# A decoder layer on one core: value products in three steps of two bank halves, a ring of twelve heads, context on 128 partitions, and new orders of steps

## The edit

The six value steps become three: "self0" and "self1" with eight heads each and "cross" with all eight pairs. Each writes two halves of the bank, and one copy of 512 columns takes both out. The ring of exponentials has three groups of four heads in place of two. The context, `wck` and `wcv` lie on 128 partitions, of which the upper 64 are set to zero once. Several tiles share storage (`y` is `y_s`, the scratch of row 0 lies in two tiles), `X2BUF` falls from 3 to 2, and all five lists of steps are new; among the lags, kv goes from -3 to -4, project.k from 0 to 1, attend.19 and the second half of the value steps from 3 to 4. The lists of ScalarE, VectorE and GpSimd are left out here.

```diff
...
 NEG = -1e9
 NBUF = 3
 X1BUF = 4
-X2BUF = 3
+X2BUF = 2
 XBUF = 8
 CBUF = 4
 GROUP = 4
...
 BELOW = -1e-30
 
 SP_ORDER = [
-    "-2:start.kv0 2:parts_in -2:row0_in -5:start.row0 -6:load_x -2:start.later -2:spread 8:store 3:shift_in",
-    "-1:load_ctx 1:parts_out",
+    "0:load_ctx 1:parts_out 1:parts_in -4:row0_in 2:shift_in -8:load_x -8:start.row0 -4:spread -6:start.kv0",
+    "-36:start.later 7:store",
 ]
 PE_ORDER = [
-    "5:up.0 4:pv.self3 2:early.1 3:attend.0 2:late.1 -34:start.c 3:attend.1 4:tail.self0 -43:start.u 3:attend.2",
-    "0:ctxt 5:up.1 2:late.2 3:attend.3 2:early.2 3:attend.4 0:out 4:tail.cross 3:attend.5 -4:r0.probs_t 2:late.3",
-    "3:attend.6 2:early.3 3:attend.7 -4:r0.mix -3:start.bp 4:tail.self1 -75:start.q0 3:attend.8 2:late.4",
-    "3:attend.9 2:early.4 3:pv.self0 -4:r0.mix_t 3:attend.10 3:attend.11 1:project.v 4:tail.y 2:late.5 2:early.5",
-    "3:attend.12 4:tail.proj 3:attend.13 5:up.2 -3:kv 2:early.6 3:attend.14 2:late.6 3:attend.15 -68:start.kv0",
-    "3:pv.self1 0:x1t -6:r0.scores 3:attend.16 2:early.7 3:pv.cross0 3:attend.17 2:late.7 0:project.q -3:q 5:down",
-    "3:attend.18 3:attend.19 0:project.k 2:shift_t -4:r0.ctx 3:pv.self2 4:x2t 1:early.0 1:late.0 3:pv.cross1",
+    "-4:r0.ctx -6:r0.scores -5:r0.probs_t 5:up.0 4:attend.19 4:pv.self1 1:project.k 3:shift_t 2:early.0",
+    "4:pv.cross 5:up.1 -22:start.c -62:start.kv0 2:late.0 4:tail.self0 1:project.v 3:attend.0 2:early.1",
+    "3:attend.1 -1:ctxt 4:tail.cross 3:attend.2 2:late.1 3:attend.3 2:early.2 3:attend.4 4:tail.self1 3:attend.5",
+    "5:up.2 2:early.3 3:attend.6 2:late.2 -25:start.u 3:attend.7 -3:q 4:tail.y 3:attend.8 2:early.4 3:attend.9",
+    "2:late.3 4:tail.proj 3:attend.10 -1:out 3:attend.11 -5:r0.mix 2:early.5 2:late.4 3:attend.12 -4:kv 5:down",
+    "3:attend.13 2:late.5 2:early.6 -75:start.q0 3:attend.14 3:pv.self0 0:x1t 3:attend.15 2:late.6 -5:r0.mix_t",
+    "3:attend.16 -4:start.bp 4:x2t 0:project.q 3:attend.17 2:early.7 3:attend.18 2:late.7",
 ]
...
-PV_UNITS = ["self0", "cross0", "self1", "self2", "self3", "cross1"]
+PV_UNITS = ["self0", "self1", "cross"]
 
 BANKS = {
     "l": ["kv", "q", "ctxt", "r0.scores", "r0.probs_t", "r0.mix", "r0.mix_t", "r0.ctx"],
...
     QC = 2 * S
     COLS = QC + S + SC
     BIAS = 5 * E
-    PADS = 12
+    PADS = 15
 
     parts_dram = nc.dram_tensor("parts_dram", [P, TERMS, COLS], bf16).ap()
     kv0_dram = nc.dram_tensor("kv0_dram", [B, 2 * E], f32).ap()
...
 
         w1_sb = sb("w1_sb", [P, 4, E])
         w2_sb = sb("w2_sb", [P, 5, E])
-        wk_rows_sb = sb("wk_rows_sb", [P, E])
-        wck_sb = sb("wck_sb", [CC, E])
-        wcv_sb = sb("wcv_sb", [CC, E])
+        wck_sb = sb("wck_sb", [P, E])
+        wcv_sb = sb("wcv_sb", [P, E])
         wgu_sb = sb("wgu_sb", [P, 2 * HID])
         wd_sb = sb("wd_sb", [P, 3, E])
         cols = sb("cols", [P, 9])
...
 
         x_sb = sb("x_sb", [P, XBUF, NT, E])
         xt_sb = sb("xt_sb", [P, XBUF, S])
-        ctxt_sb = sb("ctxt_sb", [CC, CBUF, 2 * SC])
+        ctxt_sb = sb("ctxt_sb", [P, CBUF, 2 * SC])
         kv_win = sb("kv_win", [P, KVBUF, SLOTS, 2 * E])
         q_sb = sb("q_sb", [P, NT, E])
         prod = sb("prod", [P, NT, CAND, H, D + 1])
...
         u_sb = sb("u_sb", [P, B, HPAD])
         c_sb = sb("c_sb", [P, B // GROUP])
         r0s = sb("r0s", [P, S])
-        r0g = sb("r0g", [P, S])
         r0exp = sb("r0exp", [P, S])
         r0max = sb("r0max", [P, 1])
         r0sum = sb("r0sum", [P, 1])
         r0rec = sb("r0rec", [P, 1])
-        r0probs_t = sb("r0probs_t", [P, NT, P])
-        r0mix = sb("r0mix", [P, E])
-        r0mix_t = sb("r0mix_t", [P, P])
-        r0pick = sb("r0pick", [P, GROUP, HPAD])
         r0ctx = sb("r0ctx", [P, GROUP])
         ctx0 = sb("ctx0", [P, B])
 
...
         shift_t = sb("shift_t", [P, P], bf16)
 
 
-        RING, CRING = 8, 4
-        p_self = sb("p_self", [P, RING, 3 * P])
+        GROUPS, CRING = 3, 4
+        p_self = sb("p_self", [P, 4 * GROUPS, 3 * P])
         p_cross = sb("p_cross", [P, CRING, 2, S])
         y_t = sb("y_t", [P, 6, S])
 
...
         rec_c = sb("rec_c", [P, NT * PAIRS, 2])
         y_s = sb("y_s", [P, NT, E])
         y_c = sb("y_c", [P, NT * PAIRS, 2 * D])
-        y = sb("y", [P, NT, E])
+        y = y_s
         yt = sb("yt", [P, S])
         res2 = sb("res2", [P, NT, E])
         x2 = sb("x2", [P, X2BUF, NT, E])
...
         wd_int = hid[:, :, :].rearrange("p c t -> p (c t)")[:, 0:3 * E].bitcast(i32)
         q0_heads = y_t[:, 0:2, :].rearrange("p g q -> p (g q)").rearrange("p (b h) -> p b h", h=HPAD)
         kv0 = yt[0:B, :]
+        wk_rows_sb = y_s[:, 0, :]
+        r0g = r0exp[:, :]
+        r0probs_t = r0s[:, :].rearrange("p (t r) -> p t r", t=NT)
+        r0mix_t = r0s[:, 0:P]
+        r0mix = r0exp[:, 0:E]
+        r0pick = r0mix[:, :].rearrange("p (b h) -> p b h", h=HPAD)
         bias_f32, bias_rest = full[:, 0:BIAS], rest[:, 0:BIAS]
         bias_parts = parts[:, :, 0:BIAS]
         cand_bias = prod2[:, 0, :, :, :].rearrange("p h d c -> p (h d c)")[:, 0:CAND * NT * H]
 
+
+        def slot(k, h):
+
+            return (4 * k + h // 4) % GROUPS * 4 + h % 4
 
         def none_slot(tile):
 
...
                 last.then_inc(s_filled[u % 2], 1)
 
             def pv(k, unit):
-                g, b = int(unit[-1]), k % NBUF
+                b = k % NBUF
                 if turn(f"pv.{unit}", k):
                     pe.wait_ge(v_emptied, turn(f"pv.{unit}", k))
                 pe.wait_ge(p_emptied, got("project.v", k))
-                if unit.startswith("self"):
-                    pe.wait_ge(masked, H * k + 4 * g + 4)
-                    for j in range(4):
-                        h = 4 * g + j
-                        mm(bank_v[32 * j:32 * j + D + 1, 0:S], v_sb[:, b, 0, h, :], p_self[:, h % RING, 0:S], start=True,
-                           stop=False)
-                    for j in range(4):
-                        h = 4 * g + j
-                        last = mm(bank_v[32 * j:32 * j + D + 1, P:2 * P], v_sb[:, b, 1, h, :], p_self[:, h % RING, S:S + P],
-                                  start=False, stop=True)
+                if unit == "cross":
+                    for u in (4, 9, 14, 19):
+                        pe.wait_ge(s_emptied[u % 2], got(f"attend.{u}", k))
+                    for g in range(2):
+                        for j in range(4):
+                            pr = 4 * g + j
+                            last = mm(bank_v[32 * j:32 * j + 2 * (D + 1), g * S:(g + 1) * S], vc_sb[:, b, pr, :],
+                                      p_cross[:, pr // 2, pr % 2, :], start=True, stop=True)
                 else:
-                    for u in (10 * g + 4, 10 * g + 9):
-                        pe.wait_ge(s_emptied[u % 2], got(f"attend.{u}", k))
-                    for j in range(4):
-                        pr = 4 * g + j
-                        last = mm(bank_v[32 * j:32 * j + 2 * (D + 1), 0:S], vc_sb[:, b, pr, :],
-                                  p_cross[:, (pr // 2) % CRING, pr % 2, :], start=True, stop=True)
+                    i = int(unit[-1])
+                    pe.wait_ge(masked, H * k + 8 * i + 8)
+                    for g in range(2):
+                        heads = [(j, 8 * i + 4 * g + j) for j in range(4)]
+                        for j, h in heads:
+                            mm(bank_v[32 * j:32 * j + D + 1, g * S:(g + 1) * S], v_sb[:, b, 0, h, :], p_self[:, slot(k, h), 0:S], start=True,
+                               stop=False)
+                        for j, h in heads:
+                            last = mm(bank_v[32 * j:32 * j + D + 1, g * S + P:(g + 1) * S], v_sb[:, b, 1, h, :], p_self[:, slot(k, h), S:S + P],
+                                      start=False, stop=True)
                 last.then_inc(v_filled, 1)
 
             def tail_self(k, t):
...
             def project_v(k):
                 b = k % NBUF
                 if k >= NBUF:
-                    act.wait_ge(v_filled, got("pv.cross1", k - NBUF))
+                    act.wait_ge(v_filled, max(got(f"pv.{u}", k - NBUF) for u in PV_UNITS))
                 act.wait_ge(p_filled, got("project.v", k))
                 copy(v_sb[:, b, :, :, 0:D], bank_p[:, 0:2 * E].rearrange("p (t h d) -> p t h d", t=NT, d=D))
                 heads = bank_p[:, 2 * E:3 * E].rearrange("p (q two d) -> p q two d", two=2, d=D)
...
 
             def attend(k, u):
                 g, r = divmod(u, 5)
-                if r == 0 and (g >= 2 or k >= 1):
-                    act.wait_ge(v_filled, got(f"pv.self{g - 2}", k) if g >= 2 else got(f"pv.self{g + 2}", k - 1))
-                if r == 4 and g % 2 == 0 and k >= 1:
-                    act.wait_ge(v_filled, got(f"pv.cross{g // 2}", k - 1))
+                if r == 0 and 4 * k + g >= GROUPS:
+                    kk, gg = divmod(4 * k + g - GROUPS, 4)
+                    act.wait_ge(v_filled, got(f"pv.self{gg // 2}", kk))
+                if k >= 1 and u == 4:
```

(32 more changed lines are left out.)

## What the kernel has to compute

```python
# x (16, 256, 128), ctx (16, 64, 64); H = 16 heads, D = 8
def local_attn(x):                     # banded: |i-j| <= 2, or i == 0, or j == 0
    s = where(mask, q @ k.T / sqrt(D), NEG) + pos_bias
    s = where(s < 0, NEG, s)
    return (softmax(s) @ v) @ wo.T + bo
def cross_attn(x, ctx):
    y = softmax(causal(q @ k.T / sqrt(D))) @ v
    y = y + softmax((x @ Wcq + bcq) @ (ctx @ Wck + bck).T / sqrt(D)) @ (ctx @ Wcv + bcv)
    return y @ Wp + bp
def ffn(x):                            # int weights times 1/127, hidden 384
    return (silu(x @ wg.T) * (x @ wu.T)) @ wd.T
x = layernorm(x + local_attn(x))
x = layernorm(x + cross_attn(x, ctx))
x = layernorm(x + ffn(x))
```

## The kernel as it stood

| what | before |
|---|---|
| median of 3 runs (lowest to highest) | 565.6 us (561.99 to 566.64) |
| the profiled execution's own time; its span | 564.98 us; 563.2 us |
| busy in the span: PE / DVE / ACT / POOL | 85% / 73% / 62% / 61% |
| granted TensorE clock, mean over the span | 0.943 |
| first and last L625 matmul (value product) start | 132.8 us, 529.9 us |
| first L439 matmul of the chain (kv of sequence 0) | 25.49 us |
| "down" (L689) of two sequences ten apart, in the chain | 195.55 us, 459.72 us |
| timeline at 260 us: from an L586 pair (0.28 us long, 128 columns) to the full-array matmul behind it | 0.11 us, start to start |
| timeline at 265 us: from the L560 pair (128 partitions, 128 columns) to the L561 pair | 0.27 us, start to start |
| PE busy in 0 to 125 us | 67.9 us |
| PE busy in 477 to 563 us | 66.0 us |

### One profiled run, no edit

How to read it: one execution, slowest core, us unless ns; L and a number is a source line. 1 busy time by engine, 2 the same in 40 slices (tenths; PEclk the granted TensorE clock), 3 DMA queues, 4 the chain that set the end, 5 groups by cost and what they waited for, 6 DMA issues and landing times.

```text
span 563.2 us, 12110 instructions
## 1 busy us (share of the span) xinstructions
PE 479.5 (85%) x4149; PEld 340.0 (60%) x4149; DVE 411.5 (73%) x1010; ACT 347.7 (62%) x873; POOL 342.3 (61%) x566
## 2 busy tenths in 40 slices
PE   1465465949999999999999999999999999899853
PEld 0243333627676777777766777676767777475542
DVE  7145546746989888889888888898998877584332
ACT  1021322337786778777867787777878787477611
POOL 4045572538687677877596869686968546254320
PEclk9999966768999999999999999999999999899986
DMA  5432247748493938393928383856539273700000
GB/s 146 121 114 77 78 125 135 151 112 175 116 206 101 185 98 168 98 175 98 180 92 157 100 159 104 151 129 126 137 63 192 76 122 95 111 2 22 6 5 19
DMA packets 86404, 63.72 MB, mean 113 GB/s; under 512 B 20344, under 2 KB 81768, under 8 KB 86344
## 3 DMA queue, kind: packets, MB, share of 16 engines
q1 hardware_dynamic: 86344, 62.96, 50.1%
HBM read 31.53 MB, written 22.56 MB: 96 GB/s over the span
## 4 chain that ended last, share of the span: by engine, by line
PE 57%; DMA 10%; POOL 9%; SPq 8%; issue 6%; DVE 5%; ACT 4%; ACTq 0%; POOLq 0%; DVEq 0%
DMA kv_win<-kv_win 5%; PE bank_v L625 4%; PE bank_s L606 4%; PE bank_t L681 4%; PE bank_t L689 3%; PE bank_m L571 3%; PE bank_t L682 3%; PE bank_v L636 2%; POOL prod L1200 2%; PE bank_v L643 2%; DMA parts_dram<-parts 2%; PE bank_m L583 2%; POOL prod L1190 2%; PE bank_l L439 2%; PE bank_s L612 2%
## 5 line engine op out<-in xcount | busy, mean ns | idle before, releaser
L1225 POOL TENSOR_SCALAR_AFFINE_SELECT p_self<-p_self 128x256 f32<-128x256 f32 x256 | 98.7, 407 | 78.7 <-ACT p_self L826 78.5
L826 ACT ACTIVATE p_self<-bank_s 128x384 f32<-128x384 f32 x256 | 120.9, 490 | 36.9 <-PE bank_s L607 35.9
L1075 DVE TENSOR_REDUCE rmax<-bank_m 128x2 f32<-128x512 f32 x128 | 88.0, 687 | 26.3 <-PE bank_m L572 26.0
L1190 POOL TENSOR_TENSOR prod<-kv_win,q_sb 128x768 f32<-128x768 f32 x32 | 58.1, 1816 | 80.1 <-DMA kv_win<-kv_win 54.6
L1082 DVE TENSOR_REDUCE rmax<-bank_m 128x8 f32<-128x512 f32 x128 | 86.9, 679 | 16.7 <-PE bank_m L586 15.7
L606 PE MATMUL bank_s<-q_st,k_st 100*128 100x256 bf16 x256 | 69.3, 279 | 3.8 <-ACT p_self L826 3.4
L1200 POOL TENSOR_TENSOR prod<-kv_win,lgated 128x896 f32<-128x896 f32 x32 | 60.4, 1895 | 0.0
L607 PE MATMUL bank_s<-q_st,k_st 100*128 100x128 bf16 x256 | 55.3, 220 | 0.0
L571 PE MATMUL bank_m<-k_st,q_st 96*128 96x512 bf16 x128 | 51.1, 399 | 2.2 <-DVE rmax L1075 1.9
L715 ACT ACTIVATE y_t<-bank_v 128x256 f32<-128x256 f32 x96 | 36.7, 382 | 22.8 <-PE bank_v L629 16.7
L958 DVE TENSOR_REDUCE lsc<-prod 128x96 f32<-128x864 f32 x32 | 33.4, 1045 | 19.5 <-POOL prod L1190 19.5
(11 more groups left out here) (184 smaller groups left out, 1206.4 us busy)
## 6 DMA issues: line engine op xcount, KB each, us to landing
q_st<-parts_dram SPq DMA_DIRECT2D x32, 384.0 KB, 6.5
kv_win<-kv_win SPq DMA_DIRECT2D x32, 224.0 KB, 5.2
parts_dram<-parts SPq DMA_DIRECT2D x16, 384.0 KB, 2.6
k_st<-parts_dram SPq DMA_DIRECT2D x32, 192.0 KB, 4.9
kv_win<-kv_dram SPq DMA_DIRECT2D x16, 256.0 KB, 7.2
parts_dram<-parts SPq DMA_DIRECT2D x16, 256.0 KB, 2.9
parts_dram<-parts SPq DMA_DIRECT2D x16, 240.0 KB, 2.9
parts_dram<-parts SPq DMA_DIRECT2D x16, 160.0 KB, 2.7
```

The lines of the kernel that those rows point to most:

```text
L826: A(p_self[:, (4 * g + r) % RING, :], bank_s[u % 2][:, 0:3 * P], ACT.Exp, scale=SCALE).then_inc(s_emptied[u % 2], 1)
L1075: V.tensor_reduce(rmax[:, :, pair, 1], bank_m[0][:, :].rearrange("p (v k) -> p v k", v=2), X, ALU.max).then_inc(m_emptied[0], 1)
L1190: TT(prod[:, t, :, :, 0:D], keys.rearrange("p c (h d) -> p c h d", d=D), q_sb[:, t, :].rearrange("p (h d) -> p h d", d=D).unsqueeze(1).bro ...
L1225: nc.gpsimd.affine_select(out=diag, in_=diag, compare_op=ALU.is_ge, fill=0.0, base=0, pattern=[[0, 2], [1, P]], channel_multiplier=-1).the ...
```

## A guess before measuring

TensorE was taken to set the steady pace; 9.6 us from fewer split-array steps and 6.5 us from the context take about 16 us off its work, not all coming through: 550 us forecast, range 535 to 564.

## Timing with the edit

The kernel now needs 6.0% less time.

The changed kernel takes 530.12 us (median of 4, 528.04 to 531.09) against 565.36 us (median of 4): a ratio of 0.9404, 95% interval 0.9353 to 0.9455, or about 34 us less (the medians lie 35.2 us apart). The profiled execution has a span of 526.3 us against 563.2.

What follows compares the result with a forecast made beforehand.

Steps and rivals of the forecast that it cites:

- the cost of the split array: TensorE, value steps: 0.09 us to enter the split array and about 0.11 us to drain it.
- the ring and the copies: Wider ring of exponentials and fewer ScalarE copies: said to ease other waits, no size given.
- one more round for kv lengthens the filling a little: Filling: kv gets one more round, a little longer; at worst a whole round of about 18 us, giving 573 us.
- TensorE sets the pace in the steady part: Steady stretch: TensorE busy for all 32.00 us, VectorE for 28.73 and ScalarE for 24.43.
- 0.6 us per sequence for three fewer entries and exits of the split array: TensorE, value steps: three steps fewer save about 0.6 us per sequence, 9.6 us in all.
- 0.4 us per sequence for the context on 128 partitions: TensorE, context's key and value projections: some 0.2 us saved on each, 6.5 us in all.
- the 16 forecast: TensorE's work: both array changes together were to remove about 16 us, not all of it coming through.
- VectorE, 93% busy, would stop TensorE more often, a few us in all: Steady part: VectorE needs 23.7 us per sequence, 93% of a 25.4 us period, so it stops TensorE more often.
- The period of 26.4 us: Time per sequence before the change, taken from ten "down" steps lying 264.2 us apart.
- the forecast's 25.4 for after: Steady part: period in us per sequence expected after the change, at which VectorE would be 93% busy.

## Looking back

### Why the prediction was wrong

The forecast was 550 us, with a range of 535 to 564; the kernel takes 530.1. The direction held, and the cost of the split array that it was built on was real, but the larger cause was not in the sum: of about 34 us, some 20 came from the new lists of steps and what goes with them, and some 13 from the two changes of the array's use.

**The main cause, missed: the new lists of steps.** With the value products' halves parted again and the context back on 64 partitions, so that only the lists, the wider ring, the three larger copies and the shared storage were left of the change, the kernel took 543.0 us, a ratio of 0.9646 to the kernel before. That is 20 us of the 34, by the ratios. The larger part of it is waits for one set of transfers, which the new lists took out of the chain, as the next step shows. In the traces the first output projection then comes 11.4 us earlier than before, the next eight rounds are 6.1 us shorter, and the rest lies in the emptying. The forecast gave the ring and the copies no more than eased waits, without a size, and charged the lists a little time in the filling.

**The step that one more round for kv lengthens the filling a little, as nothing else stands in that round, failed, and was the largest miss.** In the changed kernel the first output projection comes 14.4 us earlier (144.95 us against 159.33). The extra round is there: the kv steps of the first four sequences span 30.8 us before (from kv of sequence 0 to that of sequence 3), and the first five span 40.1 us after. But the three rounds behind it take 61.6 us in place of 80.2; the other 5 us are an earlier start of the first kv (2.4 us) and the way from the last of these kv steps to the projection. In the changed kernel GpSimd's candidate products no longer wait for the transfers that bring each token's neighbours; before, each of the four rounds from 35 to 121 us ran through those transfers to the products, and GpSimd waited 43 us for them between 20 and 160 us. The kernel before with the transfers, their issues and their wait taken out (its local attention then leaves out the neighbours) has its first projection at 148.13 us and takes 551.7 us, 11.2 us less than the kernel before beside it; the changed kernel without them gains 1 us. With the array parts undone and the lists kept, the first projection comes at 147.89 us. TensorE's granted clock does not explain it: 1.2 GHz, the lower of its two levels, was granted for some 44 us up to 131 us before, for some 48 us up to 119 us after, and for 65 us with the array parts undone. (In the kernel before without the transfers it was 34 us, so the clock may hold part of that kernel's own gain.) The wait was in the trace of before, the second longest of GpSimd (54.6 us in total, up to 13.2 us at once); the forecast counted rounds and their mean length and did not ask what the rounds were waiting for.

**TensorE sets the pace in the steady part: right.** From 253 to 285 us TensorE is busy for 32.00 us of 32 in both kernels, and over four whole rounds it is idle for 0.47 us of 27.5 before and for 0.07 of 25.7 after.

**0.6 us per sequence for three fewer entries and exits of the split array: right in price, wrong in number.** Parting the halves of the value steps again, without a new wait for their bank, costs 0.56 us in a full round (a pass group of the same shape holds the next matmul for 0.33 us where the array changes, for 0.22 us where it doesn't). In total it came to 3.7 us and not 9.6, 533.8 us against 530.1, and in the traces the eight full rounds pay it (4.5 us), while the last seven pay 0.9 us in sum and the filling nothing. The Trainium skill, "TensorEngine Tiling (Array Packing)", section "Key Properties", says that a change of tiling mode drains TensorE; the traces here agree, with about 0.1 us to enter and 0.11 us to leave.

**0.4 us per sequence for the context on 128 partitions: right, slightly low.** With 64 partitions back, a full round takes 0.46 us more and the kernel 536.6 us, 6.5 us above the changed kernel. That this is the total forecast to the tenth is luck: 16 rounds at 0.46 us would be 7.4. Here zeros on 64 more partitions are cheaper than the same product over 64. Both array parts together are worth 12.9 us by the kernel with both undone (543.0 to 530.1), more than the 3.7 and 6.5 us that they cost one at a time and less than the 16 forecast.

**That VectorE, 93% busy, would stop TensorE more often, a few us in all: the share came out and the consequence failed.** VectorE is busy for 92% of four whole rounds (93% of the 32 us from 253 us), and TensorE's listed idle time fell from 0.47 to 0.07 us a round over them. So an engine with a slack of 7 or 8% was hardly waited for here. That the new lists put its work far enough ahead is the likely reason; no run tests it.

**The period of 26.4 us, from which VectorE's share was worked out, was low.** It mixed full rounds with those of the emptying. Full rounds took 27.5 us before and 25.7 after; the forecast's 25.4 for after came near by luck, from a start 1.1 us too low and a gain of 1.0 us in place of 1.9.

The steady gain of the lists is 0.78 us a round (27.51 to 26.73), of which 0.47 is idle time of TensorE that went. The same transfers seem to hold about half of it: the kernel before takes 27.09 us a round without them, over four rounds. How the rest divides between the order, the ring of twelve heads and the larger copies stays open, as no run separates them.

### What to carry to other kernels

Where steps are spread over rounds, look in the filling for a transfer in the chain of waits that returns in each round: here the extra round took 9 us, and the three behind it 19 us less. When TensorE is full, look at the starts of successive matmuls and not at busy shares, and compare whole rounds, as counts in a fixed stretch depend on where it falls. Products that split the array were worth grouping here, and a lone product over half the partitions was worth padding with zeros. Ask how many rounds will pay a price before multiplying it: the parted halves cost theirs mainly in the eight full rounds, the context in the emptying too. When a step is moved to test a cost, keep its distance to the next user of its bank, or the test measures a wait of its own.

### What the runs showed of the hardware

A pair of float32 matmuls over 64 partitions and 64 columns took longer than the same pair over 128 partitions: 0.37 us against 0.16 to the start of the next one, and 0.09 us more to get in. With the two halves of each value step parted by another step of TensorE, two choices of that step, with the same three partings a round, differed by 14.7 us over the kernel (548.5 against 533.8 us), four times the 3.7 us by which the better one exceeds the kernel with the halves together. TensorE's waits for ScalarE's copy of the bank (0.6 us for 512 columns) ahead of the transposes and of the cross step are listed with 9.9 us in the one and 2.0 us in the other; where the rest of the difference comes from stays open.
